# The decay's diagonal in a linear-attention chain: added by VectorE to the transition matrix, or multiplied by TensorE

### What is the reference?

```python
def wkv7(r, w, k, v, a, b):
    dT = jnp.exp(resh(w))
    def step(S, inp):
        rt, dt, kt, vt, at, bt = inp
        sa = jnp.einsum('bhij,bhj->bhi', S, at)
        S = S * dt[:, :, None, :] + sa[..., None] * bt[:, :, None, :] + vt[..., None] * kt[:, :, None, :]
        y = jnp.einsum('bhij,bhj->bhi', S, rt)
        return (S, y)
    ...
```

### Which lines change?

The twelve scalings that make `DG` move from the first step of `state` to the first step of `chunk`, three for each tile. VectorE adds `DG` to the low-rank part as it comes out of PSUM, and writes the sum to `BN`; ScalarE copies only columns 0:64, behind that addition. The four products with `DG` (two sequences, two heads) are left out of each of the six links. The trace records two matmuls for each of these products.

```diff
@@ pe, state
                 pe.wait_ge(i_act, 4 * u + 3, "bd")
-                pe.wait_ge(s_act, u, "DG")
                 for b in range(2):
                     for hr in heads:
-                        pe.e.matmul(ps[hr, k, b * 64:b * 64 + 64], BN[hr, z, ck, b, 64:128], Sx[hr, s, b, :],
-                                    start=(b == 0), stop=False, skip_group_check=True)
-                for b in range(2):
-                    for hr in heads:
-                        m = pe.e.matmul(ps[hr, k, b * 64:b * 64 + 64], DG[hr, s, b, :], Sx[hr, s, b, :],
-                                        start=False, stop=True, skip_group_check=True)
+                        m = pe.e.matmul(ps[hr, k, b * 64:b * 64 + 64], BN[hr, z, ck, b, 64:128], Sx[hr, s, b, :],
+                                        start=(b == 0), stop=True, skip_group_check=True)
@@ act, chunk
-            if s == 2:
+            if s == 0:
+                at = 3 * (tile % 2)
+                gv = G[:, u % 3, 8 * (tile // 2):8 * (tile // 2) + 8]
+                act.wait_ge(e_dve, u, "G")
+                if u:
+                    act.wait_ge(i_dve, k - 4, "bn")
+                for i in range(at, at + 3):
+                    m = act.e.activation(DG[:, i, tile // 2, :], w["eye2"], ACT.Copy, scale=gv[:, i + 1:i + 2])
+                m.then_inc(*i_act(k, "DG"))
+            elif s == 2:
...
             elif s == 9:
                 c_ = (tile % 2) * 4
-                act.wait_ge(i_dve, k, "q")
+                act.wait_ge(i_dve, k, "bn")
                 unit_free(act, u)
                 act.e.activation(by(Y[:, z, cols], 32), ps[:, 0:4, 160:192], ACT.Copy).then_inc(*i_act(k, "q"))
-                act.e.activation(BN[:, z, c_:c_ + 4, tile // 2, :].rearrange("p c (a n) -> p c a n", a=2),
-                                 ps[:, 0:4, 0:192].rearrange("p c (a n) -> p c a n", a=2)[:, :, :, 0:64],
+                act.e.activation(BN[:, z, c_:c_ + 4, tile // 2, 0:64], ps[:, 0:4, 0:64],
                                  ACT.Copy).then_inc(*i_act(k, "bd"))
@@ act, state
-            if s < 0:
-                act.wait_ge(e_dve, u, "G")
-                if u:
-                    act.wait_ge(s_pe, u - 1, "y")
-                gv = G[:, u % 3, :].rearrange("p (b c) -> p b c", b=2)
-                for ck in range(1, 7):
-                    for b in range(2):
-                        m = act.e.activation(DG[:, ck - 1, b, :], w["eye2"], ACT.Copy, scale=gv[:, b, ck:ck + 1])
-                m.then_inc(*s_act(u, "DG"))
-            elif s == 9:
+            if s == 9:
@@ dve, chunk, s == 9
                                     ALU.add).then_inc(*i_dve(k, "q"))
+                odd, b = tile % 2, tile // 2
+                dve.wait_ge(i_act, k, "DG")
+                dve.e.tensor_tensor(BN[:, z, 3 * odd + 1:3 * odd + 4, b, 64:128], ps[:, 1 - odd:4 - odd, 96:160],
+                                    DG[:, 3 * odd:3 * odd + 3, b, :], ALU.add).then_inc(*i_dve(k, "bn"))
```

### What does the profiler show before the change?

The page is one execution under the profiler, slowest core; times in us unless marked ns, Lnnn a source line. Parts: engine busy times, 40 slices in busy tenths (PEclk is TensorE's granted clock), DMA queues, the critical chain, the costliest instruction groups (busy, mean ns, idle before and its releaser), DMA issues.

```text
span 3386.4 us, 100459 instructions
## 1 busy us (share of the span) xinstructions
PE 2923.9 (86%) x43306; PEld 1947.2 (58%) x43306; DVE 2373.2 (70%) x4766; ACT 1966.8 (58%) x3543; POOL 999.9 (30%) x1214
## 2 busy tenths in 40 slices
PE   6999999998648888888669999999999998499994
PEld 4555555564235555555336665666666666388873
DVE  4766776775658888888656777677777774377774
ACT  3544444444348888888346667666766764266651
POOL 1332333221621221212212323223323332145552
PEclk8998999999779999999878989898999997599996
DMA  7476678300144444442200000000000000156666
GB/s 283 177 287 232 246 296 220 69 2 1 39 143 133 137 137 136 135 136 66 75 1 4 10 10 13 10 11 10 12 10 11 13 10 12 71 209 219 223 220 173
DMA packets 161610, 355.85 MB, mean 105 GB/s; under 512 B 13821, under 2 KB 98559, under 8 KB 154896
## 3 DMA queue, kind: packets, MB, share of 16 engines
q1 hardware_dynamic: 147088, 323.99, 28.3%
q0 software_dynamic: 14080, 25.45, 2.2%
HBM read 136.36 MB, written 216.67 MB: 104 GB/s over the span
## 4 chain that ended last, share of the span: by engine, by line
PE 58%; DVE 17%; ACT 16%; issue 6%; DMA 2%; SPq 1%; POOL 1%; DVEq 0%; POOLq 0%; ACTq 0%
PE ps L136 5%; PE ps L1560 4%; PE ps L138 4%; PE ps L137 4%; PE ps L1630 3%; PE ps L347 2%; PE ps L906 2%; DVE t L495 2%; ACT t L1045 2%; ACT t L1043 2%; PE ps L351 2%; PE ps L913 2%; PE ps L302 2%; PE ps L308 2%; PE ps L332 2%
## 5 line engine op out<-in xcount | busy, mean ns | idle before, releaser
L246 POOL TENSOR_SCALAR_AFFINE_SELECT t<-t 128x512 f32<-128x512 f32 x256 | 169.0, 660 | 584.1 <-ACT t L435 584.1
L435 ACT ACTIVATE t<-ps 128x768 f32<-128x768 f32 x256 | 206.9, 808 | 228.1 <-PE ps L334 228.1
L1560 PE MATMUL ps<-t 128*128 128x512 f32 (+1 forms) x608 | 287.3, 660 | 47.4 <-DVE t L2114 12.9
L136 PE MATMUL ps<-t 128*128 128x512 f32 (+1 forms) x660 | 278.1, 421 | 36.2 <-DVE t L477 14.9
L495 DVE TENSOR_REDUCE t<-ps 128x2 f32<-128x512 f32 (+1 forms) x512 | 260.7, 551 | 64.3 <-PE ps L308 64.1
L138 PE MATMUL ps<-t 128*128 128x512 f32 (+1 forms) x660 | 257.6, 390 | 0.0
L137 PE MATMUL ps<-t 128*128 128x512 f32 (+1 forms) x660 | 257.0, 389 | 0.0
L1371 POOL DMA_INDIRECT deltas<-t x92 | 94.4, 1026 | 507.1 <-DVE t L1317 485.0
L2823 POOL DMA_INDIRECT answers<-t x156 | 154.2, 989 | 161.7 <-DVE t L2794 120.3
L2461 POOL TENSOR_TENSOR t<-t 128x128 f32<-128x128 f32 x128 | 67.2, 525 | 437.2 <-ACT t L1954 437.2
L483 DVE SCALAR_TENSOR_TENSOR t<-t,ps 128x512 fp32r<-128x512 f32 x128 | 95.5, 746 | 134.4 <-ACT t L413 71.2
(11 more groups left out here) (441 smaller groups left out, 8245.0 us busy)
## 6 DMA issues: line engine op xcount, KB each, us to landing
paired<-t SPq DMA_DIRECT2D x14, 8384.0 KB, 38.3
t<-experts SPq DMA_DIRECT2D x39, 1536.0 KB, 6.9
sorted<-t SPq DMA_DIRECT2D x22, 1950.0 KB, 8.8
t<-in_wP SPq DMA_DIRECT2D x92, 320.5 KB, 3.6
experts<-t SPq DMA_DIRECT2D x8, 1536.0 KB, 5.6
t<-sorted SPq DMA_DIRECT2D x39, 260.0 KB, 6.0
t<-answers SPq DMA_DIRECT2D x16, 512.0 KB, 6.7
t<-in_wE SPq DMA_DIRECT2D x8, 768.0 KB, 37.9
```

Of the source, the lines that this page charges most:

```text
L136: pe.e.matmul(out, a[0], b[0], start=start, stop=False, skip_group_check=True)
L246: pool.e.affine_select(own, own, [[0, 2], [0, 2], [1, 128]], ALU.is_ge, 0.0, base=0, channel_multiplier=-1).then_inc(*kept(b, j))
L435: act.e.activation(pt[:, p, :, :], ps[:, k:k + 2, 0:384], ACT.Exp, scale=float(8 ** -0.5)).then_inc(*prob(b, j))
L1560: pe.e.matmul(ps[out, k, :], lhs, rhs, start=True, stop=True).then_inc(*e_pe(u, name))
```

### How long did it take before?

| | before |
|---|---|
| median of 3 runs | 3399.66 us (3398.17 to 3412.61) |
| profiled execution, its own time | 3388.09 us |
| its span in the trace | 3386.4 us |
| mean granted clock of TensorE | 0.914 of full speed |
| PE busy | 2923.9 us (86%) |
| PE weight loads | 1947.2 us (58%) |
| DVE busy | 2373.2 us (70%) |
| ACT busy | 1966.8 us (58%) |
| POOL busy | 999.9 us (30%) |
| chain that ended last, by engine | PE 58%, DVE 17%, ACT 16%, issue 6%, DMA 2% |

### Faster or slower?

Faster: a run takes 2.4% less time than it did.

The changed kernel takes 3336.83 us (median of 10 runs, 3305.98 to 3371.15); the kernel before took 3413.19 us in the same series (10 runs, 3388.2 to 3422.64). The ratio is 0.9764, with a 95% interval of 0.9722 to 0.9806: about 80 us faster. This ratio is one of means and leaves out the three runs after that are over 1.5% longer than the shortest; the medians of all ten give 0.9776, which is 76 us, and their means 0.9798, which is 69 us.

The account below looks back on a forecast made before the run. The prediction took TensorE to bound the linear-attention stage. Products 42 plus block 35, less scalings 26 and addition 5, gave a gain of some 46 us: 3353 us, 3325 to 3384 us in 8 of 10 cases.

Parts of the forecast that it names:

- What idle time TensorE has there comes from hand-offs: Linear-attention stage: TensorE, 184.84 of 200 us busy at granted clock 0.91, idles only for hand-offs to VectorE and ScalarE.
- The products: Diagonal products on TensorE: eight recorded matmuls take 0.4 to 0.5 us, so 96 chain steps save 40 to 45 us.
- The block: Twelve scalings ahead of the tanh, 2.85 us in each of 16 units: 46 us at most, about 35 real.
- The give-back: Scalings remain, three ahead of each tile, 1.03 us each time; 0.4 of them on the path cost 26 us.
- The addition: VectorE's addition out of PSUM, less ScalarE's shorter copy, adds 0.15 us to 64 hand-offs, perhaps half on path: 5 us.
- The rival to slower: All 64 scaling blocks and longer hand-offs on the path (75 us), only 46 us returned: near 3430 us; slower 0.06.

### Why was the prediction right in direction and too small in size?

**The outcome and its main cause.** The change made the kernel about 80 us faster (ratio 0.9764, 0.9722 to 0.9806; 76 us by the medians). The forecast was a gain of 46 us, to 3353 us. The measured 3336.83 us lies in the forecast range of 3325 to 3384 us with some luck: counted from the 3399.66 us that the forecast started from, this range ends at a gain of 75 us, and the kernel before took 3413.19 us beside the changed one.

The main cause is that the block of twelve scalings no longer stands between the end of a unit's tiles and its chain of states. TensorE's products waited there for 1.74 us per unit, a wait that is gone (their weight load waited 2.57 us and now waits 0.76 us), and the half-speed stretch (granted clock 0.50) of some 3 to 7 us that followed it in every unit looked at went with it. With that move alone the kernel took 0.9827 (0.9764 to 0.9889) of its time before, 59 us less. The products left out are the second cause: with nothing but them taken away it took 0.9881 (0.9826 to 0.9936), 40 us less. These two intervals overlap, so which is the larger goes by the point values and is not shown. The two together, without VectorE's addition, gave 0.9774 (0.9726 to 0.9822), 77 us less; whether the gains add up, and how much the products give once the block is moved, these totals do not resolve.

**The missing term: the clock.** The forecast said "What idle time TensorE has there comes from hand-offs", priced the wait by its own length, and had no term for the clock, whose mean of 0.91 it took as it was. That is the step that failed. A mean of 0.91 was in fact full speed with one to three half-speed stretches per unit, and the one found in every unit followed a wait of TensorE. That the wait causes the stretch is shown by the kernel before with only this wait filled, by throw-away products on TensorE: the stretch left all twelve units looked at, the mean granted clock of its four executions was 0.922 to 0.927 against 0.902 to 0.918 before, and the kernel took 0.9942 (0.9889 to 0.9996) of its time, with no work taken away.

How much the clock gave is an estimate. In the profiles the mean of twelve units (the time from one unit's last addition to the next one's) shrank from 72.37 to 67.36 us, by 5.0 us. The kernel before at the full clock is seen in five units of the kernel with its wait filled: 68.20 us. The changed kernel at the full clock needs 65.54 us. So work and waits gave 2.66 us a unit, and the clock the other 2.35 us. Over all 16 units, which the forecast counts with, that would be 43 and 38 us. It is too much for the stage, which shrank by 64.9 us between its first and last marker, because the last three units there gave only 4.7 us together. The sums also rest on one profile of each kernel.

The Trainium skill tells of the same thing on the page "TensorE: Matmul & The Clock Gate", section "HAM oscillation — how this bites in real kernels": a kernel whose waits for DMA send the array back to half clock in every round pays for that on top of the waits, an extra of half the time spent at half clock. The trace agrees in kind. In size it agrees for the changed kernel, whose two units at 0.93 take 5.2 us more on average than those at 1.00 and lost 5.1 us of full speed each by this rule. In the kernel before it is less: 68.2 us of full speed were lost in twelve units, 5.7 us a unit, while the units at the full clock with the wait filled are 4.2 us shorter than the mean unit before. Why it is less there no run shows.

**The products, forecast 40 to 45 us.** The forecast took that eight recorded products hold TensorE for 0.4 to 0.5 us. The chain that ended last, before, has them with that only at half speed, and with 0.23 us at the full clock (start us, us on the chain, what):

```profile
2116.94 0.43 PE ps L1755 x8
...
2125.42 0.23 PE ps L1755 x8
```

All of them together are 2.2% of that chain from 1690 to 2920 us, 27 us; the 45.3 us of busy time also count what overlaps with other products. The units agree: with the block moved, a unit at the full clock takes 66.45 us with them and 64.78 us without, 1.67 us or 27 us in all (the scalings stand in slightly different places in these two kernels). Left out alone they gave some 40 us, but then a half-speed stretch later in the unit went away too, in all eight of the twelve units that had one.

**The block, forecast 35 us less 26 us given back by the scalings at their new place.** The wait of 1.74 us a unit went, 28 us: near the 35. The give-back was too large. In the changed kernel the scalings are on the chain that ended last in only 14 of their 64 groups, with 0.71 us each, 10 us in all. And moving the block with no other edit saved 1.75 us a unit at the full clock (68.20 to 66.45), all of the wait; there the scalings stood ahead of and within two tiles only, and four groups ahead of four tiles were not timed by themselves.

**The addition, forecast 5 us.** At the full clock it costs 0.76 us a unit, 12 us. The hand-off was sized right (VectorE's 348 ns against 0.35 us, ScalarE's copy shorter by 217 ns against 0.2 us). But all 64 hand-offs at the difference of 0.13 us make only 8 us, so the rest is waits that came with the addition, or scatter between units; the runs do not separate the two. On the total the addition can't be resolved (0.9764 with it, 0.9774 without).

**The sum.** Products 27 and block 28 less addition 12 is 43 us (the three are steps from one kernel to the next, and so add up to the 2.66 us a unit). That it is close to the forecast 46 is luck: the oversized products and the oversized give-back cancelled. The rival to slower, in which all new pieces lie on the path, did not come about.

### What carries over to other kernels?

Before pricing a wait of TensorE, look at the granted clock in windows of 1 or 2 us behind it: if it falls to half there in every round, taking the wait away can be worth more than its length (here 1.7 us of wait and, by estimate, 2.35 us of clock per unit). A mean clock of 0.91 was here not a speed but a count of such stretches. Units are compared at the same clock before a cost is read from them. And products that overlap are priced by what they take on the chain that ended last (here 27 us), not by their busy time (45.3 us).

### What did the runs show of the hardware that had not been expected?

- A gap in which TensorE was busy for 1.64 of 4 us was followed by some 7 us at half speed (granted clock 0.50, then 0.80 in the window where it rose), although it was busy for 1.76 to 2.00 of every 2 us from the gap's end on. In the kernel with this gap filled, by 1.67 us of products on a constant, the clock stayed at 1.00 there.
- The same code at different clocks: the changed kernel's units took 65.54 us on average at 1.00, 68.6 us at 0.95 and 70.7 us at 0.93.
- Executions of one and the same changed kernel reach from 3305.98 us at a mean clock of 0.931 to 3354.11 us at 0.912, a spread of 1.5% that is more than half of the gain, so that its size needs many runs.
